# Cross-attention and ternary FFN on eight cores: where the norm weights are read, the order of the query products, and which engine makes the first normalisation

## Chip, cores and metric

The kernel runs on all 8 cores of one Trainium2 chip. Each core takes one of the 8 batch entries and has its own copy of the weights. The metric is the device time of the slowest core in microseconds (us). On record for the kernel before are three runs: 293.94, 312.53 and 294.35 us, median 294.35 us.

## What is computed

The reference, cut to what matters here. `x` is 256 rows of 256 per core, `ctx_1024` 1601 rows of 128, and there are 16 heads of 128.

```python
def rmsnorm(x, g, eps=1e-5):
    return x * rsqrt(mean(x * x, -1) + eps) * g

def xattn(h, ctx, Wq, Wk, Wv, Wo, gq, gk):
    q = rmsnorm((h @ Wq).reshape(256, 16, 128), gq)
    k = rmsnorm((ctx @ Wk).reshape(1601, 16, 128), gk)
    v = (ctx @ Wv).reshape(1601, 16, 128)
    p = softmax(q @ k.T / sqrt(128))        # per head
    return (p @ v).reshape(256, 2048) @ Wo

x = x + xattn(layernorm(x), ctx_1024, ...)
x = x + ffn(layernorm(x), ...)   # ternary weights, 8-bit activations
```

## The kernel before

**Precision.** TensorE works in bf16. A float32 operand is split into a high half (the upper 16 bits of the float, read in place) and a low half (float minus high half, made by an engine). `product` then makes three matmuls into one bank: high by high, high by low, low by high. The low half is what must be computed before a product can be whole.

**Algebra.** k is never kept. For each pair of heads ("u", eight of them) the normalised q is turned ("turn"), multiplied by gq·gk as it is copied out (the scale of `turn_upper` and `turn_lower`), sent through Wk turned ("wk", lines `through_wk`), and the scores are ctx by that. The k projection ("k" jobs, 13 tiles of context rows in each of four groups "g" of 512 columns) is made only for the sums of squares of k, whose reciprocal root rk is the scale of the exponential. Weighted sums run over ctx itself, and Wv·Wo is applied at the end of each pair ("wvo", "den", "out").

**Order.** Every engine runs an order written out by hand. `BEFORE` is the head: turn x twice, the two q tiles of group 0 (`project`), k tiles 0 to 4, turn of pair 0 (`turn_q`), k 5 and 6, `through_wk` of pair 0, k 7. After that there are 104 steps, thirteen to a pair. In step n TensorE makes the scores of step n+3, then the jobs listed in `AT[n]`, then the weighted sum of step n (`weighted`). ScalarE makes the exponential of step n and the upper halves and squares of the jobs of step n-3, and VectorE makes p_lo of step n, adds p to the denominator, and does the lower halves of the jobs of step n-3. The normalisation of pair 1 is needed by the turn in step 2, and the products "k" of group 1 begin there too.

**Two forms of the weighted sum.** In most steps `weighted` is three bf16 products and VectorE first makes p_lo (line 666). In the steps of `f32_tiles` it is one float32 matmul (recorded as two, line 1202) on p and ctx as they are, and no p_lo is made.

**Head, engine by engine.** SyncE issues the loads in order: x, Wq of group 0, ctxT (first 640 columns), Wk of group 0, ctxT (rest), WkT of group 0, then ctx and the rest. ScalarE issues four loads of the norm weights ahead of its work: gq and gk as columns (one value in each partition) and both spread over 128 rows. TensorE makes 16 products of zeros, `WARM_UP`. GpSimd makes wq_lo and wkT_lo of group 0, then normalises q for pair 0 (`normalise_q(0)`), waits for c_hi, makes c_lo of the first five tiles, normalises q for pair 1, makes the other c_lo. Then it waits for `rk_made` 2 and makes wk_lo, wq_lo and wkT_lo of group 1 and wk_lo of group 2. VectorE makes wk_lo and cT_lo, then the roots of q (`q_scales`, line 756 and nine short rows after it), gq·gk and the guard of the exponential (`scales_and_guard`, lines 684 to 689), three sums of squares (line 741), five of the ten instructions of the first k roots (line 764 on), `turn_lower` (line 770), the other five, one sum, `qp_lower`, one sum, and both casts to c_hi (line 996).

A q projection waits for the low half of Wq before its first product:

```python
pe.wait_ge(xT_lo_made, QT)
pe.wait_ge(wq_lo_made, g + 1)
for k in range(KC):
    last = product(dst, xlnT_hi[:, k, rows], xlnT_lo[:, k, rows], wq_hi[:, k, cols], wq_lo[:, k, cols],
                   start=(k == 0), stop=(k == KC - 1))
```

## Time and profile before

| what | value |
|---|---|
| median of three runs | 294.35 us |
| the profiled execution, its own time | 293.33 us |
| its span on the slowest core (core 5) | 291.2 us |
| spans of the eight cores | 288.2 to 291.2 us |
| TensorE busy | 244.9 us, 84% |
| VectorE busy | 226.6 us, 78% |
| ScalarE busy | 211.3 us, 73% |
| GpSimd busy | 38.5 us, 13% |

The span runs from the first to the last instruction of one core. The profiled execution's own time is 2.1 us longer than the span of its slowest core. PE is TensorE's matmuls, PEld its weight loads, DVE VectorE, ACT ScalarE, POOL GpSimd and SP SyncE. An engine name with a q is its queue (DVEq). A number in brackets at the end of a row is idle time of that engine just before it, and behind the arrow is what ended it. Consecutive matmuls overlap, so the distance between the starts of two rows is what one costs.

### The profile page before, as it was taken

To read this page: it belongs to the slowest core of one execution; us is meant where nothing else is said; L and a number is where in the kernel's file an instruction comes from. 1 tells how busy PE (TensorE), PEld (TensorE's weight loads), DVE (VectorE), ACT (ScalarE), POOL (GpSimd) and SP (SyncE) were. 2 spreads that over 40 slices of the span, in tenths; PEclk is the share of its full clock that TensorE was granted. 3 is DMA by queue.
4 is the path that set the end of the run, shared out by engine and by line. 5 is a ranking of instruction groups with operands and counts; after the bars stand their busy time and mean duration, and the time that the engine had idled before them with its cause. 6 is when DMAs were issued, how large, how long until landed. Compare 5 with 4: busy or idle time off the path is not lost.

```text
span 291.2 us, 4194 instructions; the slowest of 8 cores (288.2 to 291.2 us)
## 1 busy us (share of the span) xinstructions
PE 244.9 (84%) x1164; PEld 117.2 (40%) x1164; DVE 226.6 (78%) x500; ACT 211.3 (73%) x735; POOL 38.5 (13%) x39
## 2 busy tenths in 40 slices
PE   7394875899979999999899999999999999844105
PEld 2132231344435544444455445455555444411103
DVE  4358469466968975768888898899988888799996
ACT  1175696489996899899977978889799995416051
POOL 2211608000300600001231000030000000021010
PEclk9879597799999999999999999999999999967556
DMA  5899960000000000000000000840000000000001
GB/s 121 192 232 286 321 231 0 0 1 2 0 1 2 1 0 1 2 0 0 3 1 0 0 3 0 254 181 0 0 3 0 0 0 3 0 0 0 0 1 36
DMA packets 6180, 13.69 MB, mean 47 GB/s; under 512 B 717, under 2 KB 3214, under 8 KB 5646
## 3 DMA queue, kind: packets, MB, share of 16 engines
q1 hardware_dynamic: 5582, 13.31, 15.6%
q10 hardware_dynamic: 576, 0.13, 0.4%
q8 instruction: 9, 0.15, 0.2%
q14 instruction: 13, 0.11, 0.1%
HBM read 13.17 MB, written 0.26 MB: 46 GB/s over the span
## 4 chain that ended last, share of the span: by engine, by line
PE 64%; DVE 18%; ACT 7%; issue 6%; DMA 3%; POOL 1%; SPq 0%; DVEq 0%; ACTq 0%; POOLq 0%
PE bank L1060 19%; PE bank L1062 18%; PE bank L1061 18%; PE bank L1202 5%; ACT squares_out L481 4%; DMA wq_all<-in_Wq 3%; ACT p_f L537 3%; DVE acc L802 2%; PE bank L1130 2%; PE bank L1219 1%; DVE qT_lo L770 1%; DVE p_f L935 1%; DVE f_h L709 1%; DVE x_res L825 1%; DVE f_am L941 1%
## 5 line engine op out<-in xcount | busy, mean ns | idle before, releaser
L537 ACT ACTIVATE p_f<-bank,guard,rk 128x256 f32<-128x256 f32 (+1 forms) x208 | 107.8, 590 | 25.3 <-PE bank L1062 23.0
L666 DVE TENSOR_TENSOR p_lo<-p_f 128x512 bf16<-128x512 f32 (+1 forms) x86 | 61.9, 721 | 35.8 <-ACT p_f L537 34.8
L802 DVE TENSOR_TENSOR acc<-acc,p_f 128x512 f32<-128x512 f32 (+1 forms) x88 | 66.0, 750 | 3.7 <-ACT p_f L537 3.3
L481 ACT ACTIVATE squares_out<-bank 128x128 bf16<-128x128 f32 x220 | 59.2, 324 | 5.1 <-PE bank L1062 4.9
L481 ACT ACTIVATION_READ_ACCUMULATOR squares_out<-bank 128x1 f32 x220 | 51.8, 257 | 0.0
L1060 PE MATMUL bank<-qp_hi,cT_hi 128*128 128x512 bf16 (+1 forms) x104 | 40.2, 386 | 1.1 <-issue 1.1
L1062 PE MATMUL bank<-qp_hi,cT_lo 128*128 128x512 bf16 (+1 forms) x104 | 40.4, 388 | 0.0
L1061 PE MATMUL bank<-qp_lo,cT_hi 128*128 128x512 bf16 (+1 forms) x104 | 40.3, 388 | 0.0
L1060 PE MATMUL bank<-p_f,c_hi 128*128 128x512 bf16 (+1 forms) x86 | 33.6, 391 | 0.5 <-ACT o_f L453 0.5
L1062 PE MATMUL bank<-p_f,c_lo 128*128 128x512 bf16 (+1 forms) x86 | 33.5, 390 | 0.0
L1061 PE MATMUL bank<-p_lo,c_hi 128*128 128x512 bf16 (+1 forms) x86 | 32.7, 380 | 0.0
L1060 PE MATMUL bank<-wk_f,cT_hi 128*128 128x512 bf16 x52 | 21.5, 413 | 8.8 <-DVE qT_lo L770 5.0
L405 POOL TENSOR_TENSOR qf<-qf,rq 128x512 f32<-128x512 f32 x8 | 10.8, 1368 | 105.2 <-DVEq L758 105.2
L1062 PE MATMUL bank<-wk_f,cT_lo 128*128 128x512 bf16 x52 | 21.1, 406 | 0.0
L1061 PE MATMUL bank<-wk_lo,cT_hi 128*128 128x512 bf16 x52 | 20.7, 399 | 0.0
L1202 PE MATMUL bank<-p_f,ctx_f 128*128 128x512 f32 x36 | 18.5, 595 | 0.0
L1061 PEld LDWEIGHTS bank<-qp_lo,cT_hi 128*128 128x128 bf16 (+1 forms) x104 | 10.2, 98 | 17.0 <-issue 6.1
L1060 PEld LDWEIGHTS bank<-qp_hi,cT_hi 128*128 128x128 bf16 (+1 forms) x104 | 10.3, 99 | 16.4 <-issue 6.4
L1062 PEld LDWEIGHTS bank<-qp_hi,cT_lo 128*128 128x128 bf16 (+1 forms) x104 | 10.3, 100 | 12.9 <-issue 1.1
L825 DVE SCALAR_TENSOR_TENSOR x_res<-bank,rec,x_res 128x256 f32<-128x256 f32 x32 | 13.9, 476 | 1.0 <-PE bank L1062 0.8
L1062 PEld LDWEIGHTS bank<-p_f,c_lo 128*128 128x128 bf16 (+1 forms) x86 | 8.3, 96 | 11.3 <-issue 0.3
L1060 PEld LDWEIGHTS bank<-wk_f,cT_hi 128*128 128x128 bf16 x52 | 5.3, 103 | 17.7 <-DVE qT_lo L770 7.4
(179 smaller groups left out, 369.9 us busy)
## 6 DMA issues: line engine op xcount, KB each, us to landing
wq_all<-in_Wq SPq DMA_DIRECT2D x4, 512.0 KB, 14.3
...
```

The source lines that it names most:

```text
L405: pool.tensor_tensor(q4, q4, r4, ALU.mult).then_inc(q_normed, 1)
L481: ins = act.activation(squares_out[:, n % 2, h], src[:, h], ACT.Square, accum_out=sums[:, j:j + 1])
L537: e = act.activation(p_f[0:rows, t, q], bank[0:rows, s, q], ACT.Exp, scale=rk[0:rows, g, at + j:at + j + 1], bias=guard[0:rows, 1:2])
L666: dve.tensor_tensor(dst, src, hi, ALU.subtract).then_inc(made, 1)
L709: yield from link(dve.scalar_tensor_tensor(out=h, in0=z, scalar=v, in1=z, op0=ALU.mult, op1=ALU.mult))
L802: dve.tensor_tensor(acc[0:rows, u % 2, :], a, p_f[0:rows, t, :], ALU.add).then_inc(added, 1)
L825: ins = dve.scalar_tensor_tensor(out=x_res[:, c % QT, :], in0=bank[:, bank_at(i), j * DIM:(j + 1) * DIM], scalar=rec[:, u % 2, c:c + 1], i ...
L1060: pe.matmul(dst, a_hi, b_hi, start=start, stop=False)
L1061: pe.matmul(dst, a_hi, b_lo, start=False, stop=False)
L1062: return pe.matmul(dst, a_lo, b_hi, start=False, stop=stop)
L1130: last = pe.matmul(dst[:, a * DIM:(a + 1) * DIM], wvT[:, h * C:(h + 1) * C], wo_f[:, h, :], start=True, stop=True)
L1202: last = pe.matmul(dst, ctx_f[0:rows, t, :], p_f[0:rows, t, :], start=start, stop=stop)
```

## The change

Six edits, in the words of the code:

- **Norm weights.** The four loads of ScalarE's queue are gone. gq and gk are read as rows over 128 partitions only, on SyncE's queue between Wk of group 0 and the second part of ctxT. The column gq·gk is now made by VectorE from the rows: multiply by the identity, sum along the row.
- **Query products.** `project` of a q tile makes its four products with the high half of Wq as soon as Wq has landed, and only then waits for wq_lo and makes the last two.
- **First normalisation.** `normalise_q(0)` leaves GpSimd; VectorE makes it (`normalise_first`) right after `q_scales(0)`.
- **VectorE's head** is put in another order: cT_lo of the first part ahead of wk_lo, `scales_and_guard` ahead of the second part of cT, the first cast to c_hi right after the normalisation, and all ten instructions of the first k roots behind `turn_lower`.
- **GpSimd** waits for `rk_made` 1 ahead of the normalisation for pair 1, and makes wk_lo of group 1 before it waits for `rk_made` 2.
- **`f32_tiles`** goes from one tile in pair 0, two in pairs 1 to 4 and three in pairs 5 to 7 (18 in all) to one in pairs 0 to 3 and two in pairs 4 to 7 (12). `WARM_UP` goes from 16 to 6. `idle_work` is new and, with an empty table `IDLE_WORK`, makes nothing.

```diff
-    WARM_UP = 16
+    WARM_UP = 6
+
+    IDLE_WORK = {}
...
-        return (6,) if u == 0 else (4, 8) if u < 5 else (3, 6, 9)
+        return (6,) if u < 4 else (4, 9)
...
             load_wk(0)
+            sp.dma_start(g_rows[:, 0, :], gq.partition_broadcast(P)).then_inc(ld["g"], 16)
+            sp.dma_start(g_rows[:, 1, :], gk.partition_broadcast(P)).then_inc(ld["g"], 16)
...
             wkT_lower(0)
-            normalise_q(0)
             split_ctx(0, 0, K_PART)
+            pool.wait_ge(rk_made, 1)
             normalise_q(1)
             split_ctx(1, K_PART, NT)
+            wk_lower(1)
             pool.wait_ge(rk_made, 2)
-            wk_lower(1)
...
-                dve.wait_ge(ld["g"], 64)
-                yield from link(dve.tensor_tensor(g_cols[:, 2:3], g_cols[:, 0:1], g_cols[:, 1:2], ALU.mult))
+                dve.wait_ge(ld["g"], 32)
+                dve.wait_ge(ident_made, 4)
+                yield from link(dve.tensor_tensor(g_rows[:, 0, :], g_rows[:, 0, :], g_rows[:, 1, :], ALU.mult))
+                dve.tensor_reduce(guard[:, 0:1], g_rows[:, 0, :], AX.X, ALU.max, apply_absolute_value=True)
+                yield from link(dve.tensor_tensor(g_rows[:, 1, :], g_rows[:, 0, :], ident[:], ALU.mult))
+                yield from link(dve.tensor_reduce(g_col[:], g_rows[:, 1, :], AX.X, ALU.add))
                 dve.sem_inc(g_made, 1)
-                yield from link(dve.tensor_tensor(g_rows[:, 0, :], g_rows[:, 0, :], g_rows[:, 1, :], ALU.mult))
-                yield from link(dve.tensor_reduce(guard[:, 0:1], g_rows[:, 0, :], AX.X, ALU.max, apply_absolute_value=True))
...
+            def normalise_first():
+
+
+                dve.wait_ge(rq_made, 1)
+                dve.wait_ge(q_copied, QT)
+                q4 = qf[:, :, 0:2 * D].rearrange("p t (h d) -> p t h d", h=2)
+                r4 = rq[:, 0, :].rearrange("p (t h) -> p t h", t=QT)[:, :, 0:2].unsqueeze(3).to_broadcast([P, QT, 2, D])
+                dve.tensor_tensor(q4, q4, r4, ALU.mult).then_inc(q_normed, 1)
+
+            def c_upper(t0, t1):
+                dve.wait_ge(ld["ctx"], 32)
+                dve.tensor_copy(c_hi[:, t0:t1, :], ctx_f[:, t0:t1, :]).then_inc(c_hi_made, 1)
...
                 if JOBS[i] == ("x", QT - 1, 0):
+                    cT_lower(0)
                     wk_lower0()
-                    cT_lower(0)
+                    whole(scales_and_guard())
                     cT_lower(1)
                 elif JOBS[i] == ("q", QT - 1, 0):
                     whole(q_scales(0))
-                    whole(scales_and_guard())
-                elif JOBS[i] == ("k", K_PART - 1, 0):
-                    for _ in range(5):
-                        next(early)
+                    normalise_first()
+                    c_upper(0, K_PART)
                 elif JOBS[i] == ("turn", 0, 0):
                     whole(early)
...
+                    idle_work(JOBS[i], dst)
                     pe.wait_ge(xT_lo_made, QT)
+                    pe.wait_ge(ld_wq[g], 16)
+                    for k in range(KC):
+                        pe.matmul(dst, xlnT_hi[:, k, rows], wq_hi[:, k, cols], start=(k == 0), stop=False)
+                        pe.matmul(dst, xlnT_lo[:, k, rows], wq_hi[:, k, cols], start=False, stop=False)
                     pe.wait_ge(wq_lo_made, g + 1)
                     for k in range(KC):
-                        last = product(dst, xlnT_hi[:, k, rows], xlnT_lo[:, k, rows], wq_hi[:, k, cols], wq_lo[:, k, cols],
-                                       start=(k == 0), stop=(k == KC - 1))
+                        last = pe.matmul(dst, xlnT_hi[:, k, rows], wq_lo[:, k, cols], start=False, stop=(k == KC - 1))
```

On TensorE the head begins, in the kernel before, with the products of zeros, the turns of x and the first q tile, in which each product with wq_lo (the low half) stands between two others:

```order
L1253 MATMUL bank<-zeros 128x512 x16
L1102 MATMUL bank<-ident,xln 128x128 x4
L1060 MATMUL bank<-wq_all,xlnT_hi 128x512
L1061 MATMUL bank<-wq_lo,xlnT_hi 128x512
L1062 MATMUL bank<-wq_all,xlnT_lo 128x512
L1060 MATMUL bank<-wq_all,xlnT_hi 128x512
L1061 MATMUL bank<-wq_lo,xlnT_hi 128x512
L1062 MATMUL bank<-wq_all,xlnT_lo 128x512
```

The same place in the changed kernel:

```order
L1277 MATMUL bank<-zeros 128x512 x6
L1123 MATMUL bank<-ident,xln 128x128 x4
L1111 MATMUL bank<-wq_all,xlnT_hi 128x512
L1112 MATMUL bank<-wq_all,xlnT_lo 128x512
L1111 MATMUL bank<-wq_all,xlnT_hi 128x512
L1112 MATMUL bank<-wq_all,xlnT_lo 128x512
L1115 MATMUL bank<-wq_lo,xlnT_hi 128x512 x2
```

The two products with wq_lo now end the tile; their number is the same.

On VectorE, the stretch from the end of the q roots to `turn_lower` of pair 0, before (rq is the root of q, g_cols and guard are `scales_and_guard`, n2k on sq a sum of squares):

```order
L702 SCALAR_TENSOR_TENSOR rq<-nq,rq 128x8
L684 TENSOR_TENSOR g_cols<-g_cols 128x1
L686 TENSOR_TENSOR g_rows<-g_rows 128x128
L687 TENSOR_REDUCE guard<-g_rows 128x1
L688 TENSOR_SCALAR guard<-guard 128x1
L689 TENSOR_SCALAR guard<-guard 128x1
L741 TENSOR_REDUCE n2k<-sq 128x4 x3
L764 TENSOR_SCALAR n2k<-n2k 128x20
L694 TENSOR_SCALAR nk<-n2k 128x20
L695 TENSOR_SCALAR rk<-nk 128x20
L696 TENSOR_TENSOR nk<-rk 128x20
L697 TENSOR_TENSOR nk<-nk,n2k 128x20
```

And in the changed kernel, to `turn_lower` itself:

```order
L704 SCALAR_TENSOR_TENSOR rq<-nq,rq 128x8
L777 TENSOR_TENSOR qf<-qf,rq 128x2x256
L781 CAST c_hi<-ctx_f 128x640
L743 TENSOR_REDUCE n2k<-sq 128x4 x3
L785 SCALAR_TENSOR_TENSOR qT_lo<-bank,g_col,qT_hi 128x512
```

The rows of gq and gk left this stretch for the one ahead of cT, two of them more than before, and the first five k root instructions went behind `turn_lower`.

On GpSimd, from the head to group 1, before:

```order
L395 TENSOR_TENSOR wkT_lo<-wkT_f 128x512
L405 TENSOR_TENSOR qf<-qf,rq 128x2x256
L409 TENSOR_TENSOR c_lo<-ctx_f,c_hi 128x640
L405 TENSOR_TENSOR qf<-qf,rq 128x2x256
L409 TENSOR_TENSOR c_lo<-ctx_f,c_hi 128x1024
L386 TENSOR_TENSOR wk_lo<-wk_f 128x512
L390 TENSOR_TENSOR wq_lo<-wq_all 128x2x512
```

In the changed kernel one qf is gone; the order of the rest is the same, and the wait for `rk_made` 2 now stands behind wk_lo instead of ahead of it:

```order
L399 TENSOR_TENSOR wkT_lo<-wkT_f 128x512
L413 TENSOR_TENSOR c_lo<-ctx_f,c_hi 128x640
L409 TENSOR_TENSOR qf<-qf,rq 128x2x256
L413 TENSOR_TENSOR c_lo<-ctx_f,c_hi 128x1024
L390 TENSOR_TENSOR wk_lo<-wk_f 128x512
L394 TENSOR_TENSOR wq_lo<-wq_all 128x2x512
```

## Rows read from the trace of the kernel before

**Rows 1.** Cores: span, mean granted TensorE clock.

```profile
core 2: 288.2 us, clock 0.935
core 5: 291.2 us, clock 0.918
core 6: 290.7 us, clock 0.924
```

**Rows 2.** The page's 40 slices of 7.3 us, core 5.

```profile
DVE  4358469466968975768888898899988888799996
PEclk9879597799999999999999999999999999967556
```

**Rows 3.** TensorE in order of time, core 5: start, duration, row, idle before it.

```profile
12.81 0.58 PE L1060 MATMUL bank<-wq_all,xlnT_hi 128*128 128x512 bf16 x1 [4.57 <-POOL wq_lo L390]
...
13.62 0.63 PE L1062 MATMUL bank<-wq_all,xlnT_lo 128*128 128x512 bf16 x1
...
30.55 0.58 PE L1060 MATMUL bank<-qp_hi,cT_hi 128*128 128x512 bf16 x1 [1.14 <-issue]
...
44.61 0.39 PE L1060 MATMUL bank<-wk_f,cT_hi 128*128 128x512 bf16 x1 [2.41 <-POOL wk_lo L386]
...
52.13 0.40 PE L1060 MATMUL bank<-wk_f,cT_hi 128*128 128x512 bf16 x1 [3.46 <-DVE qT_lo L770]
...
57.76 0.27 PE L1060 MATMUL bank<-qT_hi,wkT_f 128*128 128x256 bf16 x1
```

**Rows 4.** TensorE, core 2, the same place of the program as the last of rows 3.

```profile
54.68 0.27 PE L1060 MATMUL bank<-qT_hi,wkT_f 128*128 128x256 bf16 x1
```

**Rows 5.** TensorE, core 6, the same place.

```profile
57.34 0.27 PE L1060 MATMUL bank<-qT_hi,wkT_f 128*128 128x256 bf16 x1
```

**Rows 6.** VectorE in order of time, core 5.

```profile
13.44 0.69 DVE L666 TENSOR_TENSOR wk_lo<-wk_f 128x512 bf16<-128x512 f32 x1 [4.30 <-DMA wk_f<-in_Wk]
...
15.75 1.23 DVE L666 TENSOR_TENSOR cT_lo<-wT,cT_hi 128x1024 bf16<-128x1024 f32 x1
...
19.79 0.17 DVE L756 TENSOR_SCALAR n2q<-n2q 128x8 f32<-128x8 f32 x1 [2.81 <-ACT squares_out L481]
...
21.92 1.05 DVE L684 TENSOR_TENSOR g_cols<-g_cols 128x1 f32<-128x1 f32 x1
...
24.02 1.86 DVE L741 TENSOR_REDUCE n2k<-sq 128x4 f32<-128x512 f32 x3
...
26.93 0.74 DVE L770 SCALAR_TENSOR_TENSOR qT_lo<-bank,g_cols,qT_hi 128x512 bf16<-128x512 f32 x1
...
29.77 0.68 DVE L666 TENSOR_TENSOR qp_lo<-bank,qp_hi 128x512 bf16<-128x512 f32 x1
...
30.96 1.09 DVE L996 CAST c_hi<-ctx_f 128x640 bf16<-128x640 f32 x2
```

**Rows 7.** VectorE, core 6, the first and the fourth of those rows.

```profile
16.80 0.69 DVE L666 TENSOR_TENSOR wk_lo<-wk_f 128x512 bf16<-128x512 f32 x1 [7.05 <-DMA wk_f<-in_Wk]
...
20.81 0.16 DVE L756 TENSOR_SCALAR n2q<-n2q 128x8 f32<-128x8 f32 x1
```

**Rows 8.** GpSimd in order of time, core 5.

```profile
10.77 1.89 POOL L390 TENSOR_TENSOR wq_lo<-wq_all 128x1024 bf16<-128x1024 f32 x1 [8.20 <-DMA wq_all<-in_Wq]
...
21.91 1.04 POOL L405 TENSOR_TENSOR qf<-qf,rq 128x512 f32<-128x512 f32 x1 [4.04 <-DVEq L758]
...
43.43 1.04 POOL L386 TENSOR_TENSOR wk_lo<-wk_f 128x512 bf16<-128x512 f32 x1 [6.59 <-DVEq L766]
```

**Rows 9.** TensorE, core 5: a float32 weighted sum, then a three-product step.

```profile
61.06 1.02 PE L1202 MATMUL bank<-p_f,ctx_f 128*128 128x512 f32 x2
61.91 0.38 PE L1060 MATMUL bank<-qp_hi,cT_hi 128*128 128x512 bf16 x1
...
62.56 0.39 PE L1060 MATMUL bank<-wq_all,xlnT_hi 128*128 128x512 bf16 x1
```

**Rows 10.** DMA issues: KB each, us from issue to landing.

```profile
g_rows<-in_gk ACTq DMA_DIRECT2D x1, 64.0 KB, 10.7
```

More of the change, by code:

```diff
@@ L163, in xattn_ffn @@
         b2_bc = sb("b2_bc", [P, DIM])
-        g_cols, g_rows = sb("g_cols", [P, 3]), sb("g_rows", [P, 2, D])
+        g_col, g_rows = sb("g_col", [P, 1]), sb("g_rows", [P, 2, D])
         guard = sb("guard", [P, 2])
@@ L766, in k_scales @@
                 dve.sem_inc(rk_made, 1)
+            def normalise_first():
[7 more added lines that the diff above has]
+                dve.tensor_copy(c_hi[:, t0:t1, :], ctx_f[:, t0:t1, :]).then_inc(c_hi_made, 1)
             def turn_lower(j, i):
                 dve.wait_ge(qT_hi_made, i + 1)
-                dve.scalar_tensor_tensor(out=qT_lo[:, i % 2, :], in0=bank[:, bank_at(j), :], scalar=g_cols[:, 2:3], in1=qT_hi[:, i % 2, :],
+                dve.scalar_tensor_tensor(out=qT_lo[:, i % 2, :], in0=bank[:, bank_at(j), :], scalar=g_col[:, 0:1], in1=qT_hi[:, i % 2, :],
                                          op0=ALU.mult, op1=ALU.subtract).then_inc(qT_lo_made, 1)
@@ L987, in _ @@
                     whole(q_scales(0))
-                    whole(scales_and_guard())
-                elif JOBS[i] == ("k", K_PART - 1, 0):
-                    for _ in range(5):
-                        next(early)
+                    normalise_first()
+                    c_upper(0, K_PART)
                 elif JOBS[i] == ("turn", 0, 0):
                     whole(early)
-            dve.wait_ge(ld["ctx"], 32)
-            for t0, t1 in ((0, K_PART), (K_PART, NT)):
-                dve.tensor_copy(c_hi[:, t0:t1, :], ctx_f[:, t0:t1, :]).then_inc(c_hi_made, 1)
+            c_upper(K_PART, NT)
             def front_and_scale(t):
@@ L1071, in bank_free, with idle_work @@
                 return bank[:, b, :]
+            def idle_work(job, dst):
+                for _ in range(IDLE_WORK.get(job, 0)):
+                    pe.matmul(dst, zeros[:, 0:P], zeros[:], start=True, stop=True)
             def step_bank_free(b):
@@ L1105, in turn_q @@
             def turn_q(j, i):
+                dst = bank_free(j)
+                idle_work(JOBS[j], dst)
                 pe.wait_ge(q_normed, i + 1)
-                dst = bank_free(j)
                 for a in range(2):
@@ L1185, in scores @@
                     step_bank_free(s)
+                if n == 0:
+                    idle_work(("scores", 0, 0), bank[:, s, :])
+                if t == 0:
+                    pe.wait_ge(qp_lo_made, u + 1)
                 product(bank[0:rows, s, :], cT_hi[:, t * P:t * P + rows], cT_lo[:, t * P:t * P + rows],
```

8 lines of the change are left out of this document (1 added, 7 removed).

## The prediction

> **What bounds the kernel now.** I read the spans of the cores first, then the page's 40 slices, then the order of time on TensorE, VectorE and GpSimd for the first 60 us, on the slowest core and on two others. The reader is to see three things.
>
> First, all that sets the cores apart lies in the head. `through_wk` of pair 1 starts at 57.76 us on core 5 and the span there is 291.2; on core 2 it starts at 54.68 and the span is 288.2; on core 6 at 57.34, with 290.7 [rows 1, 3 to 5]. The rest of the program takes 233.4, 233.5 and 233.4 us. So the forecast can be made for this one point, plus what changes behind it.
>
> Second, in the head TensorE waits and is not the bound. On core 5 it sits idle 4.57 us until wq_lo is made, 2.41 us for wk_lo of group 1 and 3.46 us for qT_lo of pair 1 [rows 3]. The granted clock is below full in slices of the first 60 us and full from there to the FFN [rows 2].
>
> Third, the chain in between runs over VectorE. From the first q root instruction to qT_lo it takes 26.93 - 19.79 = 7.14 us, and from qT_lo to the first scores 30.55 - 26.93 = 3.62 us [rows 3, 6]. What comes ahead of the q roots differs by core: on core 5 they wait 2.81 us for ScalarE's squares, so TensorE's q tiles set it; on core 6, where Wk landed late (wk_lo at 16.80 against 13.44), they stand directly behind VectorE's own cT_lo, with no wait [rows 6, 7].
>
> **The chain from q roots to scores.** Before, the 7.14 us hold ten root instructions, 2.13 (19.79 to 21.92), the norm weights and guard, 2.10 (to 24.02), three sums, 1.86, and five k root instructions, 1.05 [rows 6]. After, the roots stay at 2.13; the normalisation comes in, of which the trace shows only GpSimd's, 1.04 [rows 8]. A VectorE instruction over 512 columns with two float32 sources goes in 0.61 to 0.69 [wk_lo, rows 6]; I take 0.65 and keep both ends. The two casts to c_hi, 1664 columns, take 1.09 together [rows 6], so the 640 of the first are 0.42. With the sums that is 2.13 + 0.65 + 0.42 + 1.86 = 5.1 us, 2.0 less. Behind qT_lo all ten k root instructions now stand ahead of qp_lo, where five did: qT_lo 0.66, ten at 0.21 (a fifth of the 1.05), one sum 0.62, qp_lo 0.68 and a hop 0.1 make 4.15 instead of 3.62. That is only 0.5 more, since VectorE waited a little there before. Sum: 9.25 us instead of 10.76, **1.5 us less** on every core.
>
> The norm weights' column was one 128x1 multiply and took 1.05 us, started with GpSimd's qf of 1.04 [rows 6, 8]: it sat behind it. The Trainium skill (SBUF — State Buffer, "SBUF: two separate sides") says that a VectorE instruction in a two-port mode or with two SBUF inputs and a GpSimd instruction take one shared port pair in turn, each for its whole length. By that rule taking the first qf off GpSimd is right; but the same rule speaks against the early cast, since it frees GpSimd's c_lo to run beside the three sums. They have one source, so by the rule they would not wait; the sum above would stay. No row shows such a sum beside GpSimd; if it waited, the cost would be one c_lo of 640 columns, some 1.2 us by the 1.89 of 1024 [rows 8], and I keep that as the upper end.
>
> **What comes ahead of the q roots, core 5.** Wq has landed when wq_lo starts, 10.77 [rows 8], x is turned by then, so the q tiles can start there instead of at 12.81. From the start of the q tiles to the roots is 19.79 - 12.81 = 6.98. Products stand 0.41 apart there, (13.62 - 12.81) / 2, against 0.65 / 3 = 0.22 at full clock [rows 3, 9]: this is the 1.2 GHz level. The four products with the high half take 1.6, to 12.4; wq_lo is ready at 12.7, so 0.3 is lost: roots at 10.77 + 6.98 + 0.3 = 18.05 by this way. By VectorE: wk_lo ends at 14.05; then the wait for gk, which took 10.7 us to land [rows 10] and now stands behind Wk on one queue: 0 to 1.0, I take 0.3; the weights' six instructions: the 2.10 less the column's 1.05 and its hop, plus two rows of 0.33, 1.6; cast to cT_hi 0.67 (1024 of those 1664 columns), cT_lo 1.23 [rows 6], and up to 1.04 behind a GpSimd instruction, 0.3: 14.05 + 0.3 + 1.6 + 0.67 + 1.23 + 0.3 = 18.15. The larger holds, 18.15 against 19.79, **1.6 us less**. With the 1.5 above the first scores come 3.1 us sooner, at 27.4.
>
> **Core 6.** wk_lo ends at 17.4, then 0.3 + 1.6 + 0.67 + 1.23 + 0.8 (the port taken as GpSimd's wkT_lo comes) = 4.6, roots at 22.0 against 20.81: the moved block costs 1.2 there. Net gain 0.3 us. Its cover is gone: where Wk lands late, the norm weights lie on the path.
>
> **Group 1.** GpSimd's wk_lo (1.04) runs before `rk_made` 2 instead of behind it [rows 8]. The 2.41 us wait of TensorE goes, but what comes next is the wait for qT_lo of pair 1, which VectorE reaches after seven instructions that alternate with GpSimd's four, now three. So not 2.41 is gained but at most the 1.04: I take 0.9, bounds 0 and 1.04.
>
> **Behind 57.76.** A float32 step costs 61.91 - 61.06 = 0.85 us, a three-product step 62.56 - 61.91 = 0.65 [rows 9]. Six tiles change: TensorE saves 1.2. VectorE gets six p_lo of 0.61 to 0.69. It is at 7 to 9 tenths there [rows 2]; where a pair's turn hangs on it, each pays in full. With three of six hidden badly half, +0.6: net -0.6, bounds -1.2 and +2.5 (none hidden: 3.7 - 1.2).
>
> **WARM_UP** goes from 16 to 6. On core 5 the q tiles ran at 1.2 GHz anyway. The ten products lie beside the load of x: nothing gained. Where the clock held, the twelve q products lose 12 x 0.19 = 2.3 us, on cores that are 3 us ahead. Bounds 0 and 2.3; I take 0.
>
> **The sum.** Core 5 would stand at 57.76 - 3.1 - 0.9 = 53.8, core 6 at 57.34 - 0.3 - 0.9 = 56.1. If a core has so late a Wk again, the slowest gains 57.76 - 56.1 = 1.6; if none has, about 4.1. (57.76 - 53.8 is 4.0; the rest is for loads that land a little sooner, since those of the norm weights no longer run beside Wq and Wk.) One core of the two had it; I take 2.6, near the middle. With 0.6 from behind: 3.2 us. Against the profiled execution, 293.3, that gives 290.1; its time is 1.0 under the median of the runs, which would give 291.1. I forecast 290.6.
>
> **Rivals.**
> - *Late Wk decides.* Core 6's case: head gain 1.6, and the p_lo eat what TensorE saves: 293.8 (midway between the two bases) - 1.6 = 292.2. For it: rows 7; against: on core 5 it had landed at 13.44. Chance 0.22.
> - *All is gained.* No late core, 4.1, and 1.2 behind, 5.3: 288.5, a little under if the waits for qT_lo shrink more. For it: VectorE has idle tenths. Against: slices at 8 and 9. With 0.5 us more from loads that land sooner, 288.0. Chance 0.20.
> - *VectorE waits for ctx.* The first cast to c_hi now stands on the path, ahead of the sums and qT_lo. Before, it came at 30.96 and no DMA ended a wait [rows 6], so all that is shown is a landing before that. VectorE reaches it at about 18.1 + 2.13 + 0.65 = 20.9. Each us of a later landing costs one; from a landing at 25.5 on (3.1 + 0.9 + 0.6 used up) the kernel is slower; at 27, 1.5 slower: 295.3. Against: ctx is the next large load behind WkT on the queue. Chance 0.06.
> - *The clock.* With six products of zeros q and the first five k tiles all go at half clock: 27 products x 0.19 = 5.1 us. ScalarE's squares hide the k tiles' part; the q tiles' 2.3 comes off the gain on cores that were at full clock, and if one of those becomes the slowest, 290.6 + 2.3 = 292.9. Chance 0.10.
> - The forecast itself: 0.42.
>
> **The numbers.** About 2% (5.9 us, under 288.5 or over 300.2) is what a measurement tells from no change. Faster by more: most of "all is gained" and a little of the forecast, 0.22. Slower by more: a quarter of the ctx rival and what I have not seen, 0.04. Within: 0.74. The range for 8 in 10 goes from 287.6 (all gained, 0.4 to spare) to 293.6 (past the clock rival).
>
> **What would show it.** Right: q tiles start when GpSimd's wq_lo starts; q roots at about 18 on a core like 5; qT_lo 5.1 us behind, scores 4.15 behind that; no wait for wk_lo of group 1, but one longer wait for qT_lo of pair 1; `through_wk` of pair 1 at 53.5 to 56 us and 232.8 us from there to the end. Wrong: a DMA as releaser of c_hi; sums of 1 us and more; k tiles at 0.41 us; more than 233.4 us behind that point, which would tell that the six p_lo cost more than the float32 steps.

## The result, and the profile after

The changed kernel takes 290.96 and 290.31 us, 290.6 on average, where the kernel before takes 293.81, 293.94 and 294.35, 294.0 on average: a ratio of 0.9884, 95% interval 0.985 to 0.9919. That is 3.4 us faster, and less than the 2% that count as a difference; the forecast was 290.6. (In part of all executions of either kernel some of the cores ran at a lower granted clock and the time was some 6% longer; these are left out, and where only one whole run of a kernel remains, the cores at the usual clock are compared instead, as "undisturbed cores".)

The profiled execution of the changed kernel takes 290.96 us. Its cores, span and mean granted clock, for [rows 1]:

```profile
core 0: 289.0 us, clock 0.940
...
core 2: 286.4 us, clock 0.928
...
core 5: 288.2 us, clock 0.929
core 6: 287.5 us, clock 0.917
```

The page's 40 slices, core 0, for [rows 2]:

```profile
DVE  4378778467859975778879898899989899799996
...
PEclk9995996899999999999999999999999999989557
```

The clock is now high in all but a few slices of the head; VectorE is fuller.

TensorE in order of time, core 0, for [rows 3]:

```profile
10.03 0.59 PE L1111 MATMUL bank<-wq_all,xlnT_hi 128*128 128x512 bf16 x1 [1.63 <-DMA wq_all<-in_Wq]
...
29.34 0.38 PE L1072 MATMUL bank<-qp_hi,cT_hi 128*128 128x512 bf16 x1 [0.34 <-DVE qp_lo L665]
...
48.68 0.61 PE L1072 MATMUL bank<-wk_f,cT_hi 128*128 128x512 bf16 x1 [7.55 <-DVE qT_lo L785]
...
54.55 0.27 PE L1072 MATMUL bank<-qT_hi,wkT_f 128*128 128x256 bf16 x1
...
97.56 0.40 PE L1072 MATMUL bank<-wk_f,cT_hi 128*128 128x512 bf16 x1 [1.47 <-DVE qT_lo L785]
```

On the slowest core `through_wk` of pair 1 starts at 54.55 us, 3.21 sooner than on the slowest core before (57.76, core 5), but 234.4 us follow it where 233.4 did. Two waits of the head, 2.41 and 3.46 us, have become one of 7.55. The last row is new: before, no core has a wait for that qT_lo.

VectorE, core 0, for [rows 6]:

```profile
12.82 0.69 DVE L665 TENSOR_TENSOR wk_lo<-wk_f 128x512 bf16<-128x512 f32 x1 [0.20 <-DMA wk_f<-in_Wk]
15.48 0.29 DVE L685 TENSOR_TENSOR g_rows<-g_rows 128x128 f32<-128x128 f32 x1 [1.97 <-DMA g_rows<-in_gk]
...
17.89 2.06 DVE L665 TENSOR_TENSOR cT_lo<-wT,cT_hi 128x1024 bf16<-128x1024 f32 x1
19.88 0.16 DVE L758 TENSOR_SCALAR n2q<-n2q 128x8 f32<-128x8 f32 x1
...
22.08 0.69 DVE L777 TENSOR_TENSOR qf<-qf,rq 128x512 f32<-128x512 f32 x1 [0.22 <-DVEq L760]
22.68 0.49 DVE L781 CAST c_hi<-ctx_f 128x640 bf16<-128x640 f32 x1
23.09 1.86 DVE L743 TENSOR_REDUCE n2k<-sq 128x4 f32<-128x512 f32 x3
24.87 0.74 DVE L785 SCALAR_TENSOR_TENSOR qT_lo<-bank,g_col,qT_hi 128x512 bf16<-128x512 f32 x1
```

GpSimd, core 0, for [rows 8]:

```profile
10.04 1.89 POOL L394 TENSOR_TENSOR wq_lo<-wq_all 128x1024 bf16<-128x1024 f32 x1 [7.47 <-DMA wq_all<-in_Wq]
17.84 1.04 POOL L399 TENSOR_TENSOR wkT_lo<-wkT_f 128x512 bf16<-128x512 f32 x1 [5.90 <-DMA wkT_f<-in_WkT]
23.25 1.40 POOL L413 TENSOR_TENSOR c_lo<-ctx_f,c_hi 128x640 bf16<-128x640 f32 x1 [4.37 <-DVE c_hi L781]
```

On this core the q tiles start with wq_lo, as forecast. VectorE then waits 1.97 us for gk, and its cT_lo of 1024 columns takes 2.06 us beside GpSimd's wkT_lo, where it took 1.23 alone [rows 6]. On the eight cores this wait for gk is 0 to 2.64 us, and the q roots start at 15.9 to 19.9. From them to qT_lo it is 4.99 us here and 4.98 on core 3, and 5.83 on the other six cores, where the first root instruction itself is held and takes 1.01; in the kernel before that was so on two cores. The three sums take 1.86 us, as before, with GpSimd's c_lo beside them.

The same places on all eight cores, in the profiled executions (median, and lowest to highest, us):

| | before | after |
|---|---|---|
| first scores | 29.3 (28.1 to 31.6) | 27.7 (26.1 to 29.3) |
| from there to the end of the wait for qT_lo of pair 1 | 20.6 (20.2 to 21.6) | 19.3 (all) |
| from there to `through_wk` of pair 1 | 5.95 (5.6 to 6.0) | 6.4 (5.2 to 6.8) |
| `through_wk` of pair 1 | 56.4 (54.7 to 57.8) | 53.1 (52.0 to 54.6) |
| from there to the end | 233.4 (233.3 to 233.6) | 234.5 (234.3 to 234.5) |

On the median core the head gains 3.3 us; behind it 1.0 is given back, in one place near 91 to 97 us. (A median is taken row by row, so the rows don't add up.)

### The profile page after: what moved, and what is told of

It is laid out like the page before. It is cut to its first block, busy times and chain, and to the rows that moved or that the text cites. A ratio compares the mean times of both kernels' runs of the same rounds, so it can differ in the third digit from the quotient of the medians.

```text
span 289.0 us, 4198 instructions; the slowest of 8 cores (286.4 to 289.0 us)
## 1 busy us (share of the span) xinstructions
PE 238.7 (83%) x1160; PEld 115.5 (40%) x1160; DVE 233.4 (81%) x508; ACT 210.7 (73%) x735; POOL 36.4 (13%) x38
## 4 chain that ended last, share of the span: by engine, by line
PE 58%; DVE 22%; ACT 8%; issue 6%; DMA 4%; SPq 2%; DVEq 0%; ACTq 0%
PE bank L1072 17%; PE bank L1074 16%; PE bank L1073 16%; ACT squares_out L485 5%; DVE acc L817 4%; DMA wT<-in_ctxT 4%; PE bank L1226 3%; ACT p_f L541 3%; PE bank L1152 2%; DVE x_res L840 1%; DVE p_lo L665 1%; DVE p_f L950 1%; DVE f_h L711 1%; DVE p_f L908 1%; PE bank L1112 1%
## 5 line engine op out<-in xcount | busy, mean ns | idle before, releaser
L665 DVE TENSOR_TENSOR p_lo<-p_f 128x512 bf16<-128x512 f32 (+1 forms) x92 | 70.1, 763 | 31.9 <-ACT p_f L541 31.1
L817 DVE TENSOR_TENSOR acc<-acc,p_f 128x512 f32<-128x512 f32 (+1 forms) x88 | 64.3, 731 | 1.5 <-ACT p_f L541 0.9
L485 ACT ACTIVATION_READ_ACCUMULATOR squares_out<-bank 128x1 f32 x220 | 52.6, 263 | 0.0
L1074 PE MATMUL bank<-qp_hi,cT_lo 128*128 128x512 bf16 (+1 forms) x104 | 39.6, 381 | 0.0
L1073 PE MATMUL bank<-qp_lo,cT_hi 128*128 128x512 bf16 (+1 forms) x104 | 39.5, 380 | 0.0
L1072 PE MATMUL bank<-p_f,c_hi 128*128 128x512 bf16 (+1 forms) x92 | 35.9, 390 | 0.5 <-ACT o_f L457 0.5
L1074 PE MATMUL bank<-p_f,c_lo 128*128 128x512 bf16 (+1 forms) x92 | 35.9, 390 | 0.0
L1073 PE MATMUL bank<-p_lo,c_hi 128*128 128x512 bf16 (+1 forms) x92 | 34.9, 380 | 0.0
L1072 PE MATMUL bank<-wk_f,cT_hi 128*128 128x512 bf16 x52 | 21.2, 408 | 12.1 <-DVE qT_lo L785 10.5
L409 POOL TENSOR_TENSOR qf<-qf,rq 128x512 f32<-128x512 f32 x7 | 9.6, 1384 | 107.6 <-DVEq L760 104.5
L1073 PE MATMUL bank<-wk_lo,cT_hi 128*128 128x512 bf16 x52 | 20.6, 396 | 0.0
L1073 PEld LDWEIGHTS bank<-qp_lo,cT_hi 128*128 128x128 bf16 (+1 forms) x104 | 10.1, 98 | 15.6 <-issue 3.9
L1074 PEld LDWEIGHTS bank<-qp_hi,cT_lo 128*128 128x128 bf16 (+1 forms) x104 | 10.2, 98 | 12.5 <-issue 0.3
L1072 PEld LDWEIGHTS bank<-wk_f,cT_hi 128*128 128x128 bf16 x52 | 5.3, 102 | 20.2 <-DVE qT_lo L785 12.5
L1072 PEld LDWEIGHTS bank<-p_f,c_hi 128*128 128x128 bf16 (+1 forms) x92 | 9.0, 97 | 9.7 <-ACT o_f L457 1.4
```

Source lines behind the costliest of these rows:

```text
L409: pool.tensor_tensor(q4, q4, r4, ALU.mult).then_inc(q_normed, 1)
L485: ins = act.activation(squares_out[:, n % 2, h], src[:, h], ACT.Square, accum_out=sums[:, j:j + 1])
L665: dve.tensor_tensor(dst, src, hi, ALU.subtract).then_inc(made, 1)
L817: dve.tensor_tensor(acc[0:rows, u % 2, :], a, p_f[0:rows, t, :], ALU.add).then_inc(added, 1)
L1072: pe.matmul(dst, a_hi, b_hi, start=start, stop=False)
L1073: pe.matmul(dst, a_hi, b_lo, start=False, stop=False)
```

## Experiments

"The changed kernel" is the base of each but the second.

**1. `f32_tiles` as before.**

```diff
-        return (6,) if u < 4 else (4, 9)
+        return (6,) if u == 0 else (4, 8) if u < 5 else (3, 6, 9)
```

> The changed kernel with the 18 float32 steps of the kernel before; all else as changed. Theory A (the six extra p_lo cost more than TensorE saves, at one place: the wait for qT_lo of the second pair of group 1, 1.47 us in the changed kernel's trace): from through_wk of pair 1 to the end it takes 233.4 us again, 1.0 less than the changed kernel's 234.4; time about 289.7, ratio to before 0.985. Theory B (the 1.0 us behind the head comes from the head itself, for instance from the order on GpSimd): the rest still takes 234.4 us, time 290.7 or, as TensorE's saving is undone too, 291.9.

Measured: on the six undisturbed cores of the profiled execution 233.1 to 233.4 us stand behind `through_wk` of pair 1, 1.0 to 1.2 less than in the changed kernel; the wait of 1.47 us is gone. Undisturbed cores have a median span of 286.2 us against 287.5. Only one whole run was undisturbed, 293.15 us, with one core at 291.1 and the others at 284.5 to 287.1, so no ratio is given. The loss behind the head hangs on `f32_tiles`.

**2. `f32_tiles` of the changed kernel, alone in the kernel before.**

```diff
-        return (6,) if u == 0 else (4, 8) if u < 5 else (3, 6, 9)
+        return (6,) if u < 4 else (4, 9)
```

> The kernel before with the 12 float32 steps alone. Theory A: the head as before, 1.0 us more behind it: about 295.2, ratio 1.0035. Theory B: the rest is shorter by up to 1.2 us, as forecast: 293.0, ratio 0.996.

Measured: ratio 0.9987 (0.9936 to 1.0038), and 233.2 to 233.5 us behind the point, as in the kernel before. So the twelve tiles by themselves cost nothing and bring nothing: what TensorE saves is taken by the six p_lo, of which a wait of 0.68 us for qT_lo near 96 us is seen on every core, where the kernel before has none. The loss of 1.0 needs another edit beside them.

**3. Two float32 steps in pair 1 again.**

```diff
-        return (6,) if u < 4 else (4, 9)
+        return (4, 8) if u == 1 else (6,) if u < 4 else (4, 9)
```

> The changed kernel, pair 1 alone with the two float32 steps of before (tiles 4 and 8). Theory A: the 1.47 us wait for qT_lo near 97 us goes and the savings elsewhere stay: from through_wk of pair 1 to the end 233.0 us, time 289.3, the best of the three, ratio 0.984. Theory B: no change against the changed kernel, 290.7.

Measured: 232.8 to 233.0 us behind the point on the four undisturbed cores, 1.6 less than in the changed kernel and 0.5 less than before, so the 0.6 that the prediction had given to this place does appear here; median of undisturbed cores 285.2; the one whole undisturbed run 289.5 us. One more float32 step in pair 1, far ahead of it, takes the wait near 97 us away. VectorE and GpSimd there, core 0 of this kernel:

```profile
88.52 0.69 DVE L665 TENSOR_TENSOR p_lo<-p_f 128x512 bf16<-128x512 f32 x1
89.13 0.68 DVE L817 TENSOR_TENSOR acc<-acc,p_f 128x512 f32<-128x512 f32 x1
89.73 0.87 DVE L840 SCALAR_TENSOR_TENSOR x_res<-bank,rec,x_res 128x256 f32<-128x256 f32 x2
90.52 0.74 DVE L665 TENSOR_TENSOR p_lo<-p_f 128x512 bf16<-128x512 f32 x1
91.18 2.38 DVE L817 TENSOR_TENSOR acc<-acc,p_f 128x512 f32<-128x512 f32 x1
93.48 0.74 DVE L785 SCALAR_TENSOR_TENSOR qT_lo<-bank,g_col,qT_hi 128x512 bf16<-128x512 f32 x1
```

```profile
89.28 1.44 POOL L390 TENSOR_TENSOR wk_lo<-wk_f 128x512 bf16<-128x512 f32 x1 [15.03 <-DVEq L768]
```

And in the changed kernel, core 0:

```profile
90.95 0.69 DVE L665 TENSOR_TENSOR p_lo<-p_f 128x512 bf16<-128x512 f32 x1 [0.23 <-issue]
91.56 1.53 DVE L817 TENSOR_TENSOR acc<-acc,p_f 128x512 f32<-128x512 f32 x1
93.02 0.86 DVE L840 SCALAR_TENSOR_TENSOR x_res<-bank,rec,x_res 128x256 f32<-128x256 f32 x2
93.80 1.59 DVE L665 TENSOR_TENSOR p_lo<-p_f 128x512 bf16<-128x512 f32 x1
95.31 1.52 DVE L817 TENSOR_TENSOR acc<-acc,p_f 128x512 f32<-128x512 f32 x1
96.76 0.74 DVE L785 SCALAR_TENSOR_TENSOR qT_lo<-bank,g_col,qT_hi 128x512 bf16<-128x512 f32 x1
```

```profile
91.38 1.16 POOL L390 TENSOR_TENSOR wk_lo<-wk_f 128x512 bf16<-128x512 f32 x1 [15.42 <-DVEq L768]
```

The first acc starts 0.61 us behind the first p_lo. In experiment 3 GpSimd's wk_lo comes 0.76 behind that p_lo, so acc goes first and is not held, and one later acc is held once, for 2.38, beside GpSimd's wq_lo (90.67 to 93.01). In the changed kernel wk_lo comes 0.43 behind it, ahead of acc, and three VectorE instructions are held, 1.53, 1.59 and 1.52 us. From p_lo to qT_lo it is 4.96 us in the one and 5.81 in the other. The Trainium skill (SBUF — State Buffer, "SBUF: two separate sides") says that the two engines take a shared port pair in turn, each for a whole instruction; the trace agrees, with x_res, whose source is a bank of PSUM, not held in either.

**4. The rows of gq and gk first on ScalarE's queue.**

```diff
-            sp.dma_start(g_rows[:, 0, :], gq.partition_broadcast(P)).then_inc(ld["g"], 16)
-            sp.dma_start(g_rows[:, 1, :], gk.partition_broadcast(P)).then_inc(ld["g"], 16)
...
+            act.dma_start(g_rows[:, 0, :], gq.partition_broadcast(P)).then_inc(ld["g"], 16)
+            act.dma_start(g_rows[:, 1, :], gk.partition_broadcast(P)).then_inc(ld["g"], 16)
             for i in range(len(BEFORE)):
```

> The changed kernel, the two loads of the norm weights as rows issued first thing on ScalarE's queue instead of behind Wk on SyncE's. Theory A (the 1.97 us wait of VectorE for gk, and the q roots behind it, set the head): no DMA ends a VectorE wait at the row products, q roots 1.5 to 2 us earlier on the slowest cores, time 289.0 to 289.7. Rival (the loads on a second queue slow Wq and Wk, which landed at up to 12.8 us in the changed kernel and up to 16.8 us before): Wk lands later than 13 us on some core and the gain is eaten, 290.7 or more.

Measured: slower on the cores that can be compared. The wait for gk is gone, but x is turned at 9.5 to 12.2 us instead of 7.0 to 8.0, and the q tiles start at 11.5 to 14.4 instead of 9.1 to 10.1. Undisturbed cores: median 289.2 against 287.5; the one whole run 293.17. TensorE, core 0 (changed kernel: 7.32 and 10.03):

```profile
10.50 1.09 PE L1123 MATMUL bank<-ident,xln 128*128 128x128 f32 x4 [6.56 <-DVE xln L730]
12.52 0.61 PE L1111 MATMUL bank<-wq_all,xlnT_hi 128*128 128x512 bf16 x1 [0.94 <-DVE xlnT_lo L665]
```

Two loads of 64 KB at the front of a second queue cost more than they save. On core 0 x takes 6.1 us from issue to landing instead of 2.9, and on four of the six undisturbed cores the q roots now wait for ScalarE's squares, 0.18 to 1.73 us, so the late x reaches them. In the kernel before the same two loads stood on this queue behind two of 0.5 KB, and x was turned at 7.5 to 8.7: it is their place at the very front that delays it.

**5. Wait for wq_lo ahead of all q products, as before.**

```diff
-                    pe.wait_ge(ld_wq[g], 16)
-                    for k in range(KC):
-                        pe.matmul(dst, xlnT_hi[:, k, rows], wq_hi[:, k, cols], start=(k == 0), stop=False)
-                        pe.matmul(dst, xlnT_lo[:, k, rows], wq_hi[:, k, cols], start=False, stop=False)
                     pe.wait_ge(wq_lo_made, g + 1)
                     for k in range(KC):
-                        last = pe.matmul(dst, xlnT_hi[:, k, rows], wq_lo[:, k, cols], start=False, stop=(k == KC - 1))
+                        last = product(dst, xlnT_hi[:, k, rows], xlnT_lo[:, k, rows], wq_hi[:, k, cols], wq_lo[:, k, cols],
+                                       start=(k == 0), stop=(k == KC - 1))
```

> The changed kernel with the q products in the order of before, all of them behind the wait for wq_lo. Theory of the forecast (the q tiles set the q roots): q tiles start 2 us later and the first scores come about 1.6 us later: 292.3. Rival (in the changed kernel VectorE reaches the q roots only after its wait for gk and cT_lo, 19.9 us on core 0, while q's squares were ready near 17): the q tiles start 2 us later and the q roots and first scores at the same time, 290.7 to 291.0.

Measured: 290.74 to 291.47 us in four runs, ratio 0.9881 (0.9836 to 0.9926), the same as the changed kernel's 0.9884. The q tiles start 0.8 us later on the median core (10.3 against 9.5), not 2, since Wq lands sooner than in the kernel before. High halves first bring nothing that can be measured: on all cores but one the q roots follow VectorE's own work behind gk and don't wait for TensorE.

**6. GpSimd's wk_lo of group 1 behind `rk_made` 2, as before.**

```diff
-            wk_lower(1)
             pool.wait_ge(rk_made, 2)
+            wk_lower(1)
```

> The changed kernel, wk_lo of group 1 again behind the wait for the k roots. Forecast: 0.9 us of the stretch from the first scores to through_wk of pair 1 come back, the TensorE waits are two again (near 3.5 and 3 to 4.7 us) instead of one of 7.5: 291.6. Rival: wk_lo was hidden behind VectorE's own work, nothing changes: 290.7.

Measured: ratio 0.9926 (0.9893 to 0.9959), median 292.3 us; by the ratios 1.2 more than the changed kernel, with intervals that overlap; median of all undisturbed cores 288.0 against 287.5. The trace tells two things. From the first scores to the end of the wait for qT_lo it is 20.15 to 20.18 us on all cores against 19.31 to 19.34: 0.84 of the 0.9 forecast. But what follows can run at another clock. Here two waits stand, of 3.50 and 2.24 us on core 0, with products between; in the changed kernel one of 7.52. These are the two extremes, TensorE on core 0 of this kernel, then on core 6 of the changed kernel:

```profile
41.20 0.58 PE L1072 MATMUL bank<-wk_f,cT_hi 128*128 128x512 bf16 x1 [3.50 <-POOL wk_lo L390]
...
48.72 0.40 PE L1072 MATMUL bank<-wk_f,cT_hi 128*128 128x512 bf16 x1 [2.24 <-DVE qT_lo L785]
...
52.68 0.27 PE L1072 MATMUL bank<-qT_hi,wkT_f 128*128 128x256 bf16 x1
```

```profile
46.20 0.61 PE L1072 MATMUL bank<-wk_f,cT_hi 128*128 128x512 bf16 x1 [7.52 <-DVE qT_lo L785]
...
52.99 0.27 PE L1072 MATMUL bank<-qT_hi,wkT_f 128*128 128x256 bf16 x1
```

From the wait's end to `through_wk` it is 3.96 us in the first and 6.79 in the second, at products of 0.40 and 0.61 us; the windows of these two stretches, where the figure behind the five engines is the granted clock, give 1.00 and 0.57, the 2.4 and nearly the 1.2 GHz level:

```profile
48.72:52.68 3.96, 3.96 (x18) 1.74 (x19) 1.26 (x3) 2.91 (x17) 0.00 (x0) 1.00 0.00 0
```

```profile
46.20:53.00 6.80, 6.80 (x19) 2.46 (x20) 1.84 (x3) 3.30 (x18) 0.00 (x0) 0.57 0.00 0
```

Only cores 0 and 6 of this kernel look like the first, those whose second wait is 2.24 us; their products between the two waits had run at 0.50. The other six, with a second wait of 3.05 to 4.71 us, take 5.25 to 6.77 us at clocks of 0.57 to 0.74, as the changed kernel's cores do (5.23 to 6.79, at 0.57 to 0.75). The medians are 5.5 and 6.4. But in the other kernels here with one wait of 7.5 us the same stretch has a median of 5.7 (62 cores, 5.3 to 6.9), so the 6.4 belongs in good part to this one execution. The clock behind the wait may take some 0.3 of the 0.84 back on the median core; that it takes more is not shown, and the timed runs lean to the changed kernel.

**7. The rows of gq and gk ahead of Wk on the same queue.**

```diff
-            load_wk(0)
             sp.dma_start(g_rows[:, 0, :], gq.partition_broadcast(P)).then_inc(ld["g"], 16)
             sp.dma_start(g_rows[:, 1, :], gk.partition_broadcast(P)).then_inc(ld["g"], 16)
+            load_wk(0)
```

> The changed kernel, the two loads of the norm weights on SyncE's queue one place earlier, ahead of Wk of group 0. Theory (VectorE's wait for gk, 1.97 us on core 0 of the changed kernel, delays the first scores by as much): the wait goes or falls under 0.5 us, wk_lo waits up to 0.7 us instead, first scores about 1.3 us earlier on the slowest cores: 289.4. Rival (loads of 512-byte rows land late wherever they stand, and take Wk and ctxT with them): the wait moves to Wk and nothing is gained, 290.7 or more.

Measured: ratio 0.9899 (0.9839 to 0.9959), not to be told from the changed kernel. The wait for gk is gone on all cores, but wk_lo waits 3.59, 4.11 and 3.78 us for Wk on three of them, and core 5, the slowest with 291.2, is the late-Wk case of the prediction. VectorE there:

```profile
17.95 0.69 DVE L665 TENSOR_TENSOR wk_lo<-wk_f 128x512 bf16<-128x512 f32 x1 [3.78 <-DMA wk_f<-in_Wk]
```

**8. GpSimd's other work behind qT_lo of pair 1.** It waits for that qT_lo, instead of for `rk_made` 2, ahead of wq_lo of group 1, wkT_lo and wk_lo of group 2.

```diff
-            pool.wait_ge(rk_made, 2)
+            pool.wait_ge(qT_lo_made, 2)
             wq_lower(1)
```

> The changed kernel, GpSimd's wq_lo, wkT_lo of group 1 and wk_lo of group 2 behind qT_lo of pair 1 instead of behind the k roots. Theory (the 7.5 us in which TensorE waits for that qT_lo are VectorE instructions held by those three, 2.43, 1.52 and 1.52 us instead of 0.61 each): they take 0.61 each, the wait falls to about 4 us, through_wk of pair 1 comes 3.6 us earlier from the first scores, time 287.1, ratio 0.976. Rival (the order of VectorE's work itself is the bound, or wq_lo is then late for the q tiles of group 1 and that wait replaces it): less than 1 us gained, or a new wait for wq_lo of 1 us or more near 55 us.

Measured: 286.88 to 289.42 us, ratio 0.978 (0.9729 to 0.9831): faster than the changed kernel, while the interval leaves open whether by 2% against the kernel before. TensorE's wait falls from 7.55 to 4.10 us on all cores, and from the first scores to its end it is 15.9 us instead of 19.3. VectorE ahead of qT_lo and GpSimd beside it in the changed kernel (core 0), then VectorE here (core 4), where GpSimd starts its wq_lo at 44.46:

```profile
40.83 2.43 DVE L665 TENSOR_TENSOR p_lo<-p_f 128x512 bf16<-128x512 f32 x1
43.19 1.52 DVE L817 TENSOR_TENSOR acc<-acc,p_f 128x512 f32<-128x512 f32 x1
44.63 1.52 DVE L665 TENSOR_TENSOR p_lo<-p_f 128x512 bf16<-128x512 f32 x1
```

```profile
40.83 1.89 POOL L394 TENSOR_TENSOR wq_lo<-wq_all 128x1024 bf16<-128x1024 f32 x1 [6.22 <-DVEq L768]
42.68 1.49 POOL L399 TENSOR_TENSOR wkT_lo<-wkT_f 128x512 bf16<-128x512 f32 x1
44.12 1.48 POOL L390 TENSOR_TENSOR wk_lo<-wk_f 128x512 bf16<-128x512 f32 x1
```

```profile
40.02 0.69 DVE L665 TENSOR_TENSOR p_lo<-p_f 128x512 bf16<-128x512 f32 x1
40.63 0.69 DVE L817 TENSOR_TENSOR acc<-acc,p_f 128x512 f32<-128x512 f32 x1
41.23 0.68 DVE L665 TENSOR_TENSOR p_lo<-p_f 128x512 bf16<-128x512 f32 x1
```

Three instructions are held for 3.4 us in all in the first, none in the second. No wait for wq_lo takes the place of the one that went.

**9. Sixteen products of zeros.**

```diff
-    WARM_UP = 6
+    WARM_UP = 16
```

> The changed kernel with 16 products of zeros at the head. Theory (the q tiles no longer set the q roots, as e5 showed, so their clock doesn't either): q products at full clock on some cores, but q roots and first scores where they were: 290.7, within 0.5. Rival (the forecast's clock rival): the changed kernel pays up to 2.3 us for the six: 288.5 to 290.

Measured: the q tiles run at the full clock and end at about 11.7 instead of 15.4 us on core 0, yet the q roots stand at 15.4 to 19.8 us, as far as gk and VectorE let them. One whole run, 291.11 us; undisturbed cores 287.3 against 287.5. Six or sixteen is the same here.

**10. The first normalisation on GpSimd again.**

```diff
+            normalise_q(0)
             split_ctx(0, 0, K_PART)
...
-                    normalise_first()
                     c_upper(0, K_PART)
```

> The changed kernel, the first normalisation of q again on GpSimd, with VectorE going straight to the first cast to c_hi. Theory: GpSimd's 1.04 us and two hops instead of 0.6 on VectorE, the cast waits for the shared port, the turn comes 0.5 to 0.8 us later and qT_lo 0.3 to 0.6 us: 291.2. Rival (the 0.6 us taken off VectorE's chain pay for it): qT_lo 5.0 us or less behind the q roots, 290.7 or less.

Measured: from the q roots to qT_lo 5.20 us against 4.99, and 6.06 against 5.83 where the first root is held. The normalisation in its new place is worth 0.2 us: qf beside the first cast to c_hi makes that one take 1.38, about what qf and the cast take one after the other. One whole run, 291.13 us; undisturbed cores 286.2 against 287.5. What had not been foreseen: 233.2 to 233.5 us behind `through_wk` of pair 1 on the undisturbed cores, without the loss of 1.0, though `f32_tiles` is that of the changed kernel.

**11. Experiments 3 and 8 together.**

> The changed kernel with both edits that helped: GpSimd's three lower halves behind qT_lo of pair 1 (e8), and two float32 steps in pair 1 (e3). If the two are independent: first scores to through_wk of pair 1 21 to 22.5 us, from there to the end 232.9 us, time 286.4, ratio 0.973. If e8's later GpSimd work moved the port conflict near 95 us away by itself, the rest of the program takes no less than in e8 (234.3) or in e3 (232.9) and the sum is 287.9 or between.

Measured: 285.59 to 286.54 us, ratio 0.9718 (0.969 to 0.9746), the fastest version: 21.2 to 22.4 us from the first scores to `through_wk` and 232.8 to 233.3 behind. The two gains add up, 4.6 us below the changed kernel. On one core the first cast to c_hi waits for its DMA, the third rival's place:

```profile
22.37 0.49 DVE L781 CAST c_hi<-ctx_f 128x640 bf16<-128x640 f32 x1 [0.94 <-DMA ctx_f<-in_ctx]
```

**12. Four short instructions more at VectorE's start.** `spare` is a new tile of four columns that nothing reads; VectorE is idle there.

```diff
+            for i in range(4):
+                dve.memset(spare[:, i:i + 1], 0.0)
             dve.memset(zeros[:], 0.0).then_inc(zeros_made, 1)
```

> The changed kernel with four VectorE instructions more at the very start, each a memset of one value per partition into a tile that nothing reads; VectorE is idle there from 1.1 to 3.7 us, so they cost no time. What is asked: in the changed kernel VectorE starts a p_lo near 91 us (core 0: 90.95) 0.23 us late with nothing to wait for ('issue'), and from there GpSimd and VectorE meet in the other order, which costs 1.0 us of the 234.4 behind through_wk of pair 1. In the run with the first normalisation on GpSimd, one VectorE instruction fewer, the same stretch has no such gap (p_lo 0.30 us sooner at the same distance from through_wk) and 233.4 us behind. Theory A: the gap belongs to a position in VectorE's instruction stream (reading the next part of the program), and it shows only where it falls behind short instructions; with four more ahead it falls behind a longer one, so no issue gap stands ahead of that p_lo, the acc two instructions on is held for 2.4 us once, qT_lo of pair 3 makes TensorE wait well under 1.47 us, and 233.3 to 233.6 us stand behind through_wk of pair 1; the time is about 1 us under the changed kernel's 290.7. Rival B: the gap comes from what the edit does to the engines' order (GpSimd has one qf less), not from the position: the gap stays, and 234.3 to 234.5 us stand behind.

Measured: the issue gap is gone on all cores, as theory A has it, but the order of the two engines and the loss stay: 234.0 to 234.2 us behind the point, 0.3 to 0.4 less than in the changed kernel. Ratio 0.9873 (0.9804 to 0.9943), 290.7 us. VectorE and GpSimd, core 0:

```profile
90.45 0.69 DVE L666 TENSOR_TENSOR p_lo<-p_f 128x512 bf16<-128x512 f32 x1
91.06 1.53 DVE L818 TENSOR_TENSOR acc<-acc,p_f 128x512 f32<-128x512 f32 x1
```

```profile
90.83 1.20 POOL L391 TENSOR_TENSOR wk_lo<-wk_f 128x512 bf16<-128x512 f32 x1 [15.07 <-DVEq L769]
```

GpSimd, which VectorE releases from its queue, now comes sooner as well, 0.38 us behind p_lo. Neither theory holds as written. Measured from the start of the last root instruction (rk) of that stretch, the same on every undisturbed core to 0.02 us:

| kernel | p_lo | GpSimd's wk_lo | wk_lo behind p_lo | behind the point |
|---|---|---|---|---|
| before, and experiments 1, 3, 11 | 0.33 | 1.10 | 0.77 | 232.8 to 233.6 |
| experiments 2, 10 | 0.13 | 0.88 | 0.75 | 233.2 to 233.5 |
| changed, and experiments 4 to 9 | 0.44 | 0.87 | 0.43 | 234.3 to 234.6 |
| experiment 12 | 0.13 | 0.50 | 0.38 | 234.0 to 234.2 |

Acc starts 0.61 behind p_lo. Wherever wk_lo comes later than that, one instruction is held; wherever it comes sooner, three. What moves p_lo and wk_lo by 0.2 to 0.4 us changes with how many instructions VectorE has made by then.

## Why the prediction came out as it did

The total is met, 290.6 against 290.6, by terms that miss in both directions, and that it is met so closely is luck. Between the profiled executions the gain is 2.4 us and between the runs 3.4, where the forecast said 3.2 from a base midway between the two. From the slowest core before to the slowest after, the q roots stand where they were (19.79 and 19.88, forecast 18.15), the way from them to the scores is 1.3 shorter (forecast 1.5), the way from the scores to the end of the wait for qT_lo 2.2 (forecast 0.9), and 0.2 is lost behind it: 3.2 for the head, where the late-Wk core and the good one had been averaged to 2.6. Behind the head 1.0 is lost instead of 0.6 gained.

- **What bounds the kernel: held.** The cores differ by the head, and the point chosen separates it from the rest: 234.3 to 234.5 us follow it on all cores.
- **q tiles start with wq_lo: held on cores 0 and 6** (10.03 and 10.04 on core 0). On the other six Wq has landed first and they start with x, at 9.1 to 10.1. The edit to the q products is still worth nothing that can be measured (experiment 5), since the other of the prediction's two ways to the q roots decides.
- **The wait for gk: mis-sized.** 0.3 was taken, bounds 0 and 1.0; it is 0 to 2.64, and 1.97 on the slowest core. With the 0.8 by which cT_lo is held (0.3 taken) the roots stand at 19.88 there, not at 18.15, though wk_lo ended 0.6 sooner than reckoned. This is the term that kept the first scores of core 0 at 29.34, not 27.4; the median core stands at 27.7.
- **From the q roots to qT_lo: held on two cores,** 5.0 against 5.1 where the first root is free. On the other six it is 5.8, since the first root instruction is held beside GpSimd's wkT_lo (1.01 us instead of 0.16), which the sum had left at nothing; the median core gains 1.3 there, not 2.0. The three sums beside GpSimd's c_lo take 1.86 us, so the upper end of 1.2 us for them falls away. From qT_lo to the first scores it is 4.47 on core 0, 4.15 forecast. But 0.2 us of the gain is the normalisation's (experiment 10); the rest is what moved out of the stretch.
- **Late Wk: did not come.** wk_lo starts at 10.3 to 12.8 us on all cores, where it waited for Wk until 12.5 to 16.8 before. Wq lands sooner too: wq_lo starts at 7.6 to 10.0 us, and started at 7.9 to 12.5. The prediction named the cause, the loads of the norm weights that no longer run beside Wq and Wk, and gave it 0.1 us. Experiments 4 and 7 show that the place of the two loads of rows moves them: with these first on ScalarE's queue wq_lo starts at 9.9 to 14.4, and with them ahead of Wk the rival's case comes true on three cores.
- **Group 1: held at the wait.** 0.84 of 0.9 at the wait's end (experiment 6). The prediction did not ask what the waits do to the clock behind them; the median core there shows some 0.3 taken back, within a spread of 5.2 to 6.9 us between cores with the same wait. In the whole the stretch from the scores to the wait's end still gained 1.3 on the median core, more than the 0.84; the rest comes from other edits and was not taken apart.
- **Behind the point: the step that failed.** "With three of six hidden badly half, +0.6: net -0.6" came out as +1.0, within its bounds of -1.2 and +2.5. Counting p_lo left out the meetings with GpSimd. The six p_lo by themselves just eat what TensorE saves, net 0 (experiments 2 and 10), and with one float32 step placed otherwise the rest of the program is 0.5 us shorter than before (experiment 3). What costs 1.0 is one place near 91 us, where GpSimd's wk_lo comes ahead of an acc instead of behind it. It comes of two edits together, `f32_tiles` and the first normalisation on VectorE: with either undone it is gone (experiments 1 and 10).
- **WARM_UP: held** at 0 (experiment 9). The q tiles do run at the lower level, products 0.43 apart on core 0, but they don't decide, and so the clock rival fell.
- **ctx: held** as a rival that does not decide; waits for it of 0.5 to 0.9 us appear on single cores of experiments 7, 10 and 11.
- **Against the bounds named as wrong:** "more than 233.4 us behind that point, which would tell that the six p_lo cost more than the float32 steps". The first half came true; what it was to tell did not.

What stays open: what it is in VectorE's stream that shifts p_lo and GpSimd's release by 0.2 to 0.4 us. Experiment 12 shows that four instructions without any work for the rest are enough to take the gap away, which points to its position in VectorE's stream. The Trainium skill (Runtime: NRT & Kernel Launch, "Instruction fetch mechanics") says that each engine reads its program in blocks while it runs, at a cost that is mostly hidden. The profiles record such reads, as packets of queues of the kind "instruction". In the changed kernel one of 8 KB on q14 starts 1.1 us behind the start of that last root instruction on all eight cores (91.6 us on core 0); with the four memsets it starts 0.9 us ahead of it on all eight, 2.0 us sooner, while the packets of that queue before and after it move by 0.4 at most. So this read goes with VectorE's position. In experiments 2 and 10 it comes 1.2 to 1.5 us behind on the undisturbed cores, and there is no gap; that the gap is its cost is not shown. Also open is why the undisturbed cores of experiment 10 are 1.3 us shorter: 1.0 is the place near 91 us, and the rest is not explained.
